# First network: heads as f16 halves through a DMA transpose, GpSimd's scaling one step later

**Profile.** How to read it: one execution, slowest core, us unless ns; L and a number is a source line. 1 busy time by engine, 2 the same in 40 slices (tenths; PEclk the granted TensorE clock), 3 DMA queues, 4 the chain that set the end, 5 groups by cost and what they waited for, 6 DMA issues and landing times.

```text
span 1716.8 us, 34851 instructions
## 1 busy us (share of the span) xinstructions
PE 1621.7 (94%) x10748; PEld 1182.3 (69%) x10748; DVE 1472.1 (86%) x4559; ACT 1269.9 (74%) x2753; POOL 947.3 (55%) x746
## 2 busy tenths in 40 slices
PE   3999999999999999999999999999878999999995
PEld 2677666777776777776777677766656777777773
DVE  4788888988898898889889998998788998989973
ACT  3878888777877777777778887887646767677674
POOL 3366666555545554555457766678364545445442
PEclk8999999999999999999999999999989999999997
DMA  8201100010000000000011000000100011010101
GB/s 289 89 20 38 38 22 10 6 37 0 0 0 0 0 0 0 0 0 0 0 46 27 26 14 26 25 22 17 38 13 1 20 38 38 20 38 19 32 26 37
DMA packets 49751, 45.90 MB, mean 27 GB/s; under 512 B 2432, under 2 KB 48176, under 8 KB 49648
## 3 DMA queue, kind: packets, MB, share of 16 engines
q1 hardware_dynamic: 48384, 41.87, 8.1%
q0 software_dynamic: 400, 1.97, 0.3%
q10 hardware_dynamic: 864, 0.81, 0.2%
HBM read 36.25 MB, written 8.39 MB: 26 GB/s over the span
## 4 chain that ended last, share of the span: by engine, by line
PE 61%; DVE 12%; ACT 12%; issue 6%; POOL 6%; SPq 1%; DVEq 1%; DMA 0%; ACTq 0%; POOLq 0%
PE bank L1023 22%; PE bank L1036 20%; PE bank L1097 3%; PE bank L1133 3%; DVE junk L1362 3%; PE bank L983 3%; PE bank L1011 2%; PE bank L1087 2%; ACT bank L763 2%; POOL xin L632 2%; PE bank L1107 2%; ACT gt L761 2%; DVE z L1406 1%; ACT w2l L826 1%; DVE aw L1508 1%
## 5 line engine op out<-in xcount | busy, mean ns | idle before, releaser
L1036 PE MATMUL bank<-w2h,gt 128*128 (+1 forms) x3072 | 566.3, 273 | 0.0
L1023 PE MATMUL bank<-ht,w1h 128*128 128x512 f16 x1536 | 459.1, 381 | 14.9 <-DVE gt L1425 14.0
L761 ACT ACTIVATE gt<-bank,b1c 128x512 f16<-128x512 f32 x384 | 263.5, 686 | 222.7 <-PE bank L1023 221.7
L1036 PE MATMUL bank<-w2l,gt 128*128 (+1 forms) x1536 | 419.1, 273 | 0.0
L1036 PEld LDWEIGHTS bank<-w2h,gt 128*128 128x128 f16 x3072 | 301.3, 98 | 54.8
L1425 DVE TENSOR_TENSOR gt<-bank,gt 128x512 f16<-128x512 f32 x384 | 259.2, 685 | 87.2 <-ACT bank L763 86.9
L1023 PE MATMUL bank<-ht,w1l 128*128 128x512 f16 x768 | 292.0, 380 | 0.0
L479 POOL TENSOR_TENSOR rstd<-ve,half 128x4 f32<-128x4 f32 x96 | 100.6, 1048 | 314.8 <-DVE ve L1396 240.8
L763 ACT ACTIVATE bank<-bank,b1c 128x512 f32<-128x512 f32 x384 | 253.0, 659 | 0.0
L1023 PEld LDWEIGHTS bank<-ht,w1h 128*128 (+1 forms) x1536 | 147.1, 98 | 125.5 <-issue 15.5
L1036 PEld LDWEIGHTS bank<-w2l,gt 128*128 128x128 f16 x1536 | 150.5, 98 | 43.1
(11 more groups left out here) (202 smaller groups left out, 3384.5 us busy)
## 6 DMA issues: line engine op xcount, KB each, us to landing
xs<-in_x SPq DMA_DIRECT2D x16, 512.0 KB, 4.6
xin<-in_x SPq DMA_DIRECT2D x16, 512.0 KB, 3.9
out<-xin SPq DMA_DIRECT2D x16, 512.0 KB, 3.2
adji<-in_adj SPq DMA_DIRECT2D x28, 256.0 KB, 3.7
xin<-in_L_gnn_W SPq DMA_DIRECT2D x8, 512.0 KB, 4.0
gt<-in_L_gnn_W SPq DMA_DIRECT2D x2, 1024.0 KB, 10.8
z<-in_adj SPq DMA_DIRECT2D x4, 256.0 KB, 10.4
aw<-in_L_gnn_attn_w ACTq DMA_DIRECT2D x1, 512.0 KB, 7.8
```

The source lines that it names most:

```text
L761: eng.activation(gt[:, 0, m, :], hid[HID[m]][:, :], ACT.Gelu, scale=1.0 / WS, bias=b1c[:, l, m:m + 1]).then_inc(gh_done, 1)
L1023: ins = eng.matmul(hid[HID[m]][:, :], w[:, l, k, m * 128:(m + 1) * 128], ht[own][:, a, k, :], start=(n == 0), stop=(n == 3 * KD - 1))
L1036: ins = eng.matmul(pair(ff, g), gt[:, a, k, g * N:(g + 1) * N], w[:, l, k, :], start=(k == 0 and a == 0 and w is w2h and g % 2 == 0), stop ...
```

**Starting point.**

| | before |
|---|---|
| median of 3 runs | 1716.25 us (1716.01 to 1718.19) |
| the profiled execution | 1718.61 us, span 1716.8 us, granted clock 0.982 |
| PE, DVE, ACT, POOL busy, share of the span | 94%, 86%, 74%, 55% |
| chain that ended last | PE 61%, DVE 12%, ACT 12%, issue 6%, POOL 6% |
| 560 to 730 us (middle layer): PE, DVE, ACT, POOL busy | 168.87, 151.11, 126.37, 91.09 us of 170 |
| 1250 to 1716 us (other networks): PE, DVE, ACT, POOL busy | 419.66, 386.44, 315.78, 224.36 us of 466 |
| L1478, VectorE's scaling of z2: mean at 560 to 730 us, at 1000 to 1170 us (last layer) | 1100 ns, 407 ns |
| DMA queues | 27 GB/s over the span, none at 560 to 730 us |

**Computes.**

```python
for l in range(3):
    si, sj = x @ attn_w[l, :d], x @ attn_w[l, d:]
    scores = si[:, :, None] + sj[:, None, :] + attn_b[l]
    scores = jnp.where(scores >= 0, scores, 0.2 * scores)
    attn = softmax(jnp.where(mask, scores, -jnp.inf), axis=-1)
    agg = jnp.einsum('bij,bjd->bid', attn, x)
    h = layernorm(x + agg, g1[l], beta1[l])
    ff = gelu(h @ W1[l] + b1[l]) @ W2[l] + b2[l]      # 256 -> 1024 -> 256
    x = layernorm(h + ff, g2[l], beta2[l])
```

**Modification.** ScalarE casts the normed heads `z` from SBUF to f16 high halves (`heads`, now right behind `norm1`), VectorE subtracts them for the low halves (`head_low`, in one instruction, now before `gelu_low(t, 3)`), both into a new tile `zh`, and one DMA transpose of 2048 columns per step brings `zh` into `ht`. SyncE's queue issues it, for the first two steps ScalarE's. TensorE's transposes and both PSUM evictions go. `zh` takes the place of `junk` and `edge`, so the column sums (`cols`) write their scrap over `zh`: they wait for the transpose, and half of them now come before VectorE's last low half of the step before. GpSimd's second gain (`gain2`) moves one step later in all layers behind the first steps, and its first gain waits for `norm2_end`. VectorE's work on the 16 largest weights is split in two pieces and partly moved.

```diff
 PIECES = 4 * (L - 1)
+ACT_TURNS = 2
+LATE_STEPS = NG - NG_FIRST + 1
 WAR_STEP = LAST + 5
...
-        junk = sb("junk", [128, 2, D])
-        edge = sb("edge", [128, G, N])
+        zh = sb("zh", [128, 2, KD, G, 128], F16)
+        junk = zh[:, 0, :, :, :].rearrange("p k g n -> p (k g n)").bitcast(F32).rearrange("p (a d) -> p a d", a=2)
+        edge = mask[:, NG - 2:NG, :, :].rearrange("p s g n -> p (s g n)").bitcast(F32)\
+            .rearrange("p (g n) -> p g n", g=G)
         junk_b2 = ht[1][:, :, :, :].rearrange("p a k t -> p (a k t)").bitcast(F32)[:, 0:L * D]\
...
+            def turn_heads(s):
+
+                eng.wait_ge(zl_ready, s + 1)
+                eng.dma_start_transpose(ht[s % 2][:, :, :, :].rearrange("p a k (g n) -> p (a k g) n", n=N),
+                                        zh[:, :, :, :, :].rearrange("p a k g n -> p (a k g n)")).then_inc(ht_in, 16)
+
             for g in range(NG_FIRST + 1, NG):
                 eng.wait_ge(late_edge_ready, 2 * (g - NG_FIRST) - 1)
                 load_late_adj(g)
                 piece = g - NG_FIRST
+                if piece > ACT_TURNS - 1:
+                    turn_heads(piece)
                 if 2 <= piece < PIECES:
                     eng.wait_ge(late_low, piece - 1)
                     eng.dma_start(late[:, piece % 2, :] if piece < 2 * KD else
                                   late[:, piece % 2, :].rearrange("p (k d) -> p k d", d=D),
                                   piece_of(piece)).then_inc(late_in[piece % 2], 16)
 
+            turn_heads(NG - NG_FIRST)
             eng.wait_ge(late_low, PIECES)
...
-            with eng.Fori(NG, STEPS) as s:
-                eng.wait_ge(x_stored, s - (NG - 1))
-                eng.sem_inc(x_ready, 1)
+            def back_in_place(t):
+
+                for s in range(NG if t == NG - NG_FIRST else NG + t - 2, NG + t - 1):
+                    eng.wait_ge(x_stored, s - (NG - 1))
+                    eng.sem_inc(x_ready, 1)
+
+            for t in range(NG - NG_FIRST, LAST + 1):
+                turn_heads(t + 1)
+                back_in_place(t)
 
             def load_x_again(g):
                 eng.wait_ge(entered, g - 1)
...
+            back_in_place(LAST + 1)
             load_x_again(2)
+            turn_heads(LAST + 3)
             eng.wait_ge(zero_ready, 1)
             for c in range(4):
                 for a in range(3):
                     eng.dma_start(bias0[32 * c + 4 * a:32 * c + 4 * a + 4, :], bias[c]).then_inc(mid_in, 16)
             for g in range(3, NG):
                 load_x_again(g)
+                if LAST + g + 1 < STEPS:
+                    turn_heads(LAST + g + 1)
                 if g >= NG - 2:
                     load_adj_again(g - NG + 4)
...
                     late_low_half(piece)
-                if ends and t > LAST + 2:
-                    if there(t + 2):
-                        eng.wait_ge(si_ready, t + 3)
-                    if there(t - 2) and t < STEPS:
-                        gain2(t - 2, layer(t - 2))
+                late = isinstance(t, int) and t <= LATE_STEPS
+                if there(t + 2) and not late:
+                    eng.wait_ge(si_ready, t + 3)
+                if there(t - 2) and not late and (not isinstance(t, int) or t < STEPS):
+                    gain2(t - 2, layer(t - 2))
                 if there(t + 1):
...
-                if ends:
-                    if t == STEPS:
-                        gain2(t - 1, layer(t - 1))
-                    if there(t + 1):
+                if isinstance(t, int) and t == STEPS:
+                    gain2(t - 1, layer(t - 1))
+                if isinstance(t, int) and t == STEPS - 2:
+                    gain2(t - 1, layer(t - 1))
+                    root3(t - 2)
+                    enter(t - 1, 1 - own)
+                    eng.wait_ge(si2_ready, 2)
+                if there(t + 1):
+                    if there(t - 1) and not late:
                         eng.wait_ge(z2_ready, t)
-                        gain1(t + 1, layer(t + 1), 1 - own)
+                    gain1(t + 1, layer(t + 1), 1 - own)
+                if late and there(t - 1) and t < LATE_STEPS:
+                    gain2(t - 1, layer(t - 1))
+                if ends and t != STEPS - 2:
                     root3(t - 2)
-                else:
-                    if there(t + 1):
-                        gain1(t + 1, layer(t + 1), 1 - own)
-                    if there(t - 1):
-                        gain2(t - 1, layer(t - 1))
...
                     name_labels((t - LABEL_STEP + 1) // 2, (t - LABEL_STEP + 1) // 2)
-            gain2(STEPS - 3, L - 1)
-            enter(STEPS - 3, 1)
...
+            def heads(s):
 
                 if there(s):
-                    for k in range(KD):
-                        eng.wait_ge(ht_ready, KD * s + k + 1)
-                        eng.activation(ht[own][:, 0, k, :], agg[k][:, :], ACT.Copy).then_inc(hth_done, 1)
+                    eng.wait_ge(z_ready, s + 1)
+                    eng.activation(zh[:, 0, :, :, :].rearrange("p k g n -> p g k n"),
+                                   z[:, :, :].rearrange("p g (k n) -> p g k n", k=KD), ACT.Copy).then_inc(hth_done, 1)
+
+            def turn_heads(s, own):
+
+                if there(s):
+                    eng.wait_ge(zl_ready, s + 1)
+                    eng.dma_start_transpose(ht[own][:, :, :, :].rearrange("p a k (g n) -> p (a k g) n", n=N),
+                                            zh[:, :, :, :, :].rearrange("p a k g n -> p (a k g n)"))\
+                       .then_inc(ht_in, 16)
...
                         bend(t + 2)
                         norm1(t + 1)
+                        heads(t + 1)
                     if m == 4:
-                        heads(t + 1, 1 - own)
                         exps(t + 2)
+                        if isinstance(t, int) and t + 1 < ACT_TURNS:
+                            turn_heads(t + 1, 1 - own)
...
                     eng.wait_ge(pt_copied, s + 1)
                     eng.wait_ge(x_ready, s + 1)
-                    wait(eng, htl_done, KD * s)
+                    wait(eng, ln1_chain, (2 * G + 2) * (s - 1) + G)
                     for g in range(G):
...
-                    eng.wait_ge(z_ready, s + 1)
-                    for k in range(KD):
-                        for g in range(G):
-                            ins = eng.transpose(agg[k][:, g * N:(g + 1) * N], z[:, g, k * 128:(k + 1) * 128],
-                                                ident[:, :])
-                        ins.then_inc(ht_ready, 1)
-
             def up(t, l, own, m):
                 if there(t):
                     if m == 0:
...
-            def cols(s):
+            def cols(s, graphs=range(G)):
 
                 if there(s):
                     l, slot = layer(s), slot_of(s)
-                    eng.wait_ge(x_ready, s + 1)
-                    wait(eng, bent, s)
-                    for g in range(G):
+                    if 0 in graphs:
+                        eng.wait_ge(x_ready, s + 1)
+                        wait(eng, bent, s)
+                        wait(eng, ht_in, 16 * (s - 1))
+                    for g in graphs:
                         for a in range(2):
                             wait(eng, cols_done, 2 * G * s + 2 * g + a - 1)
                             eng.scalar_tensor_tensor(out=junk[:, a, :], in0=xs[:, slot, g, :], scalar=1.0,
                                                      in1=aw[:, l, a * D:(a + 1) * D], op0=ALU.mult, op1=ALU.mult,
                                                      accum_out=sij[:, a * G + g:a * G + g + 1]).then_inc(cols_done, 1)
+                    if G - 1 not in graphs:
...
-            def head_low(s, own):
+            def head_low(s):
                 if there(s):
-                    for k in range(KD):
-                        eng.wait_ge(hth_done, KD * s + k + 1)
-                        eng.tensor_tensor(out=ht[own][:, 1, k, :], in0=agg[k][:, :], in1=ht[own][:, 0, k, :],
-                                          op=ALU.subtract).then_inc(htl_done, 1)
+                    eng.wait_ge(hth_done, s + 1)
+                    eng.tensor_tensor(out=zh[:, 1, :, :, :].rearrange("p k g n -> p g k n"),
+                                      in0=z[:, :, :].rearrange("p g (k n) -> p g k n", k=KD),
+                                      in1=zh[:, 0, :, :, :].rearrange("p k g n -> p g k n"),
+                                      op=ALU.subtract).then_inc(zl_ready, 1)
...
-            def outer_cols(s, graphs=range(G)):
+            def outer_cols(s, graphs=range(G), scrap=junk):
                 if inside(s):
                     wait(eng, fbent, s)
                     wait(eng, fspread, s)
                     for g in graphs:
                         for a in range(2):
                             wait(eng, ec_ready, 2 * G * s + 2 * g + a - 1)
-                            eng.scalar_tensor_tensor(out=junk[:, a, :], in0=xs[:, s, g, :], scalar=1.0,
```

(84 more changed lines are left out.)

**Estimate beforehand.** The prediction took the order of TensorE's matmuls to bound the first network. Its sum was 1716 - 45 - 1 + 3 = 1673 us, with 45 us gained and about 3 us lost to start and stalls; range 1655 to 1705 us.

**Outcome.** New time over old: 1.0039, so close to no change.

| | time, median (runs) | ratio to before, 95% interval |
|---|---|---|
| before | 1716.13 us (6) | |
| after | 1724.36 us, 1721.99 to 1725.18 (6) | 1.0039, 1.0028 to 1.0049 |

The changed kernel is 0.4% slower. Its profiled execution took 1723.2 us, with a span of 1721.4 us and a granted clock of 0.981, as before (0.982). From the page after: busy time by engine, two groups (busy, mean ns of one | idle time before, releaser), and the new DMA issue (us to landing).

A forecast was written before the change was run, and what follows sets the result against it.

The forecast's parts named there:

- TensorE's order sets the end: In the first network, 48 steps to about 1250 us, the order of TensorE's matmuls was said to set the end.
- 42 to 50 us from the transposes: Taking the eight transposes of a step off TensorE was to save 48 x 0.87 to 1.04 us.
- VectorE can follow a step of 23.4 us: VectorE, 89% busy in the stretch read, was to get nearly 3 us per step back in two layers and keep up.
- The subtractions are about equal: On VectorE, two eviction subtractions of 676 ns become one over 1024 columns, at about equal cost.
- VectorE's relief: In two layers GpSimd's gain waits for VectorE's scaling of z2, giving VectorE nearly 3 us per step back.
- The DMA transpose, 5 to 7 us as an estimate, just hidden: The heads' 512 KB transfer each step was to take 5 to 7 us, with about 7 us available.
- The way to the other side: Transpose in many small pieces, 10 us or more: TensorE waits 2 to 4 us every step, ending near 1810 us.
- The longer start: A longer start, together with stalls behind the longer ScalarE cast, was to cost about 3 us.
- The moved work on the 16 largest weights, 0 to 5 us: The moved top-k work was to take 0 to 5 us off the passage to the second network.

**Why the prediction was wrong.**

The forecast was 1673 us (1655 to 1705), 45 us won by TensorE; measured were 1724.36 us, 8 us lost.

**The main cause of the measured outcome.** The heads' low halves were once taken from PSUM, in two instructions of 676 ns. Now VectorE reads both inputs from SBUF, and in the first layer GpSimd's gain of the heads, also out of SBUF, runs at the same time. The one issued later then takes longer, by about what is left of the other. The timeline of the changed kernel (start, us):

```profile
356.33 2.35 POOL L522 TENSOR_TENSOR hb<-z,g1b 128x1024 f32<-128x1024 f32 x1
...
356.48 3.28 DVE L1447 TENSOR_TENSOR zh<-z,zh 128x1024 f16<-128x1024 f32 x1
...
358.76 3.20 POOL L525 TENSOR_TENSOR hb<-hb,betab 128x1024 f32<-128x1024 f32 x1
...
360.28 2.80 DVE L1508 TENSOR_SCALAR z<-z,mv,rstd 128x256 f32<-128x256 f32 x4
...
360.50 0.60 PE L1051 MATMUL bank<-ht,w1h 128*128 128x512 f16 x2 [1.06 <-DVE gt L1455]
...
363.82 0.60 PE L1051 MATMUL bank<-ht,w1h 128*128 128x512 f16 x2 [0.55 <-DVE gt L1455]
...
365.60 2.47 POOL L535 TENSOR_TENSOR xs<-xs,beta2b 128x1024 f32<-128x1024 f32 x1
...
365.78 2.57 DVE L1390 SCALAR_TENSOR_TENSOR zh<-xs,aw 128x256 f32 x1
```

GpSimd's product ends at 358.68 us, and the subtraction, issued at 356.48, ends 1.1 us behind that: it takes 3.28 us instead of 1.22. GpSimd's next instruction is stretched in turn, to 3.20 us from 2.35. TensorE waits 1.06 us for the low half behind the subtraction. It waits 0.55 us more for the one behind the scaling of z2, which GpSimd's shift stretches to 2.80 us, and one of the eight column sums takes 2.57 us beside GpSimd's second gain. With GpSimd's gain and shift of the heads cut to a sixteenth in that layer alone, which ends all three, the kernel took 1701.4 us, 22 us less than the changed one, and the first layer made good what it and the start had lost. No run separates the three. The old subtraction, with one input in PSUM, kept to 657 to 692 ns in all 96 instances. The Trainium skill, "SBUF — State Buffer", section "Who interferes with whom", says that a VectorE instruction with two SBUF inputs contends with a GpSimd instruction that reads SBUF. Its section "Summary: rules for kernel authors" adds that the second of the two to issue blocks fully until the first finishes. The trace agrees: the subtraction was issued 0.15 us behind GpSimd's product and took 3.28 us.

This cost turns a gain into a loss, but it is less than half of the miss. Without it the kernel was still only 0.9% faster than before, some 15 us where 43 were forecast. The rest is the next step.

**"TensorE's order sets the end", so 42 to 50 us from the transposes.** This is the step that failed first, and the largest term of the sum. The work did go: TensorE lost 38.4 us of busy time in all, 0.80 us a step, a little under the forecast. Its stretch was 99% busy, but it was not the only limit. With six of the eight transposes left out of the kernel before, a step of the middle layer got 0.08 us shorter for 0.66 us of work taken away, and the kernel took 1711.7 us against 1718.7. So the 1.1 us of idle time ahead of the matmuls meant that VectorE was just in time, not that it had room. The other moves give VectorE room. Against the same kernel with the heads' old way, the new way wins 5.0 us in the 21 steps behind the first layer and nothing in the ten after them.

**"VectorE can follow a step of 23.4 us."** It got most of its time back, as said: the scaling of z2 fell from 1,100 to 405 ns each, and VectorE's busy time at 560 to 730 us from 151.11 to 138.26 us, 2.3 us a step where nearly 3 were forecast:

```profile
560.00:730.00 170.00, 165.74 (x1126) 115.61 (x1124) 138.26 (x413) 129.39 (x254) 91.68 (x64) 1.00 0.11 22
```

But a step took 24.17 us (24.66 before; the prediction had the old step at 24.3). From the time in which VectorE is busy I reasoned as if it could be filled. The timeline of the changed kernel's middle layer shows a round of VectorE, GpSimd and ScalarE without TensorE in it:

```profile
642.24 2.35 POOL L535 TENSOR_TENSOR xs<-xs,beta2b  x1 [0.18 <-POOL xs L532]
...
643.71 0.91 DVE L1423 TENSOR_SCALAR ve<-mv 128x3 f32<-128x3 f32 x1
...
644.73 0.15 DVE L1426 TENSOR_SCALAR ve<-mv 128x1 f32<-128x1 f32 x1
...
646.52 2.08 ACT L773 ACTIVATE z<-z,drop,rstd 128x256 f32<-128x256 f32 x4 [0.60 <-POOL drop L512]
...
654.95 1.28 ACT L796 ACT_TABLE_LOAD   x1
...
656.83 0.65 ACT L798 ACTIVATE bank<-bank,b1c 128x512 f32<-128x512 f32 x1
...
657.51 0.69 DVE L1455 TENSOR_TENSOR gt<-bank,gt 128x512 f16<-128x512 f32 x1 [2.98 <-ACT bank L798]
...
669.10 0.15 DVE L1426 TENSOR_SCALAR ve<-mv 128x1 f32<-128x1 f32 x1
...
670.88 2.08 ACT L773 ACTIVATE z<-z,drop,rstd 128x256 f32<-128x256 f32 x4 [0.49 <-POOL drop L512]
```

VectorE's moments of the norm are ready at 644.88 us. GpSimd makes 1/sqrt and the shift from them, and ScalarE, which waits 0.60 us for that, begins its norm at 646.52. It then works without a gap: norm, cast of the heads, two blocks of GELU, a table load, the softmax's exponentials, the table back, and the block that VectorE has waited 2.98 us for. From 657.51 VectorE has no gap over 0.5 us up to its next moments, and ScalarE begins the next norm at 670.88, 24.36 us behind the last. The rounds alternate between 24.0 and 24.4 us, 24.17 in the mean, which is the step.

That this round sets the step is read from the timeline and not isolated by a run of its own. With the first low half put ahead of the gathering alone, though, the step stayed at 24.17 us and TensorE's 0.6 us of waiting only changed its name, as that reading wants. A part of the round is GpSimd's moved gain itself. Its shift now runs beside a small VectorE instruction on the way to the moments, which takes 843 ns in the mean where it took 168; no run removes this.

```profile
L1423 DVE TENSOR_SCALAR ve<-mv 128x3 f32<-128x3 f32 x7 | 5.9, 843 | 0.2
```

**"The subtractions are about equal."** True in layers two and three (1,215 ns for 2 x 676), false in the first layer (3,284 ns). VectorE's relief was counted for two layers, but a loss of the first, where GpSimd's gain keeps its old place, was put at nothing. From group 1 to group 15 that layer took 13.8 us more than before.

**The DMA transpose, 5 to 7 us as an estimate, just hidden.** Right, and a little better: 4.3 us, waited for once by TensorE, 5.9 us at the start. The way to the other side, a transpose of 10 us and more, did not come about; it does go out in many small pieces. The chance of 0.22 for a slower kernel rested on this way alone; the kernel became slower by another. The longer start was taken for a part of 3 us and was 6.6: there the cast, subtraction (3.14 us beside GpSimd) and transfer stand in a row with nothing to cover them. With TensorE's transposes put back alone, 4.0 of the 6.6 us went.

**The moved work on the 16 largest weights, 0 to 5 us.** Within the range: from group 47's gathering to the end the changed kernel wins 3.4 us, after losing 1.7 in the step before. Which of the moves gave it was not tried, and repeated runs of one kernel lie about 5 us apart, so the size may be chance.

The balance: with the heads' old way and all other moves the kernel took 1709.8 us, 0.5% less than before; the heads' new way on top of that costs 0.9%. It wins 5 us behind the first layer and loses about 14 us in the first layer, 4 us at the start and 1 us in the last step.

**What to carry to other kernels.**

An engine at 99% is a limit only if the others would let it run: leave its suspected work out in one run before counting on the saving, and look for rounds of the other engines that take as long as its own list. When an input moves from PSUM to SBUF, GpSimd's SBUF work may hold the instruction up, as it did here (up to 3.3 us instead of 1.2); price it beside that work, at the place where it will run, and not by its columns alone. Where two changes travel together, run each alone: here the helping one was the changed order, not the one that took the work off the busiest engine.

**What the runs showed of the hardware.**

- A DMA transpose from SBUF to SBUF of 128 x 2048 f16 values (512 KB) landed in 4.3 us as the median of the 46 that SyncE's queue issued, about what plain loads of 512 KB take in the same kernel (3.8 to 4.8 us); the two that ScalarE's queue issued at the start took 6.4 us. It goes out in small packets: the page after counts 99,840 packets more than before for 48 of them, 2,080 each, or about 250 bytes a packet. The Trainium skill, "Advanced Engine Details and Errata", section "X-Bar Transpose (TRN2)", says that such transfers are as fast as plain ones; for this one the trace agrees.
- VectorE's f32 subtraction with both inputs in SBUF took 1,212 ns alone and up to 3,296 ns beside GpSimd; a column sum (two SBUF inputs) 406 ns alone and up to 2,572 ns. An instruction of three columns (L1423, one SBUF tile in) took 168 ns alone and 786 to 909 ns beside GpSimd in all seven steps at 560 to 730 us.
